# Entry of the expert blocks of a perceiver kernel: places found right after the ranks, first rows transposed inside the shared down product

## The chip, the cores and the metric

The kernel runs on one core of one Trainium2 chip. The metric is the device time of one execution in microseconds (us); lower is better. The engines are TensorE (PE, matrix products), VectorE (DVE), ScalarE (ACT), GpSimd (POOL) and SyncE (SP, which here only issues DMAs). Each works through its own list of instructions in order, and the engines are tied together by semaphores.

## The reference, cut to what matters

Three residual layers run over 4 x 128 tokens of width 512: a cross attention over 4 x 2048 context rows, a linear attention, and a mixture of experts. The change touches the third alone:

```python
flat = x.reshape(-1, 512)                                  # 512 tokens
shared = silu(flat @ sg) * (flat @ su) @ sd                # one expert for all tokens
probs = softmax(flat @ router_w)                           # 8 experts
topk_p, topk_i = top_k(probs, 2)
topk_p = topk_p / (sum(topk_p) + 1e-9)
h = silu(flat @ wg[e]) * (flat @ wu[e])                    # for each expert e
routed = sum over the two chosen e of topk_p * (h @ wd[e])
x = x + shared + routed
```

## The kernel before, in words

**Stages.** The first 1136 us of the span are the cross attention; the linear attention follows to about 1210; the rest is the mixture of experts. All the matrix products concerned are made in parts: a float32 operand is split in a high part (rounded by ScalarE to fp32r, `split_high`, `rows_high`) and a low part (the rest, by VectorE, `split_low`, `rows_low`), and `product` adds three products of parts. The last product of each expert block is plain float32.

**Shared expert.** TensorE makes gate and up for four groups `f` of 128 hidden columns (`gate_or_up`; 12 products of 512 columns each for gate and for up; group 0 is made in halves, with the router between them). ScalarE takes silu, VectorE multiplies (`hidden`, L1748), ScalarE takes the high part, VectorE the low part (`h_lo`, L1750). Then the shared down product runs over `t` = 0 to 3 and four batches: 48 products into the four banks of `ps_y`. VectorE adds the residual to each bank (`y`, L1760).

**Routing.** VectorE picks two experts for each token (`choose`); its last instruction releases `route_counted`. TensorE then counts, for each token, the tokens before it with the same expert (`rank_tokens`, L1803 to L1807). VectorE turns the ranks into row numbers (`find_places`, whose last instruction writes `pos`, L1718) and finds the expert of each extra block (`find_owners`). GpSimd waits for `pos` and issues eight indirect DMAs (L1564), which scatter the normalised tokens to `row_scratch`. When all eight have landed, SyncE loads the rows of block 0 and 1 (`load_rows`, L1527), and, behind them on its queue, weights.

**Expert blocks.** 15 blocks of 128 rows. Weights come as units of 1 MB (`unit_of(j, GATE)` = 3 + 2j, `unit_of(j, UP)` = 4 + 2j) into four buffers; the load of unit v waits until `split_low(v - 4)` is done. In block j TensorE transposes rows (`turn`, L1799, into `ps_rows`), ScalarE and VectorE split them, and TensorE makes gate, up, the transposes of the block before's `hidden` into `ps_turn`, and the block before's down (L1939). In the steady state the transposes stand between the products of gate and up, one after each three. The order of each engine's list is written by hand; the lists that matter are those of `run_dve` and `run_pe`.

**Order around the change.** On TensorE the ranks stand in the middle of the up product of group 1. On VectorE `split_low(2)` (the shared down weights) stands ahead of `hidden` of group 0, and `find_places` behind `h_lo` of group 0. On TensorE the transposes of block 0's rows stand behind the whole shared down product, and in block 1 the transposes of block 0's `hidden` stand between the gate products, so that the gate waits for `e_hidden_ready`.

Of the kernel before, what the change touches and what calls it, by code (L numbers as in the profile page):

```python
# [18 lines left out]
KT = DIM // P  # L19
# [1388 lines left out]
def experts(nc, d, keep):  # L1408
    with ExitStack() as ctx:
# [227 lines left out]
        def run_dve(dve):  # L1637
# [10 lines left out]
            def split_low(v):  # L1648
                dve.wait_ge(split_hi, v + 1)
                nc.vector.tensor_tensor(w_lo[v % 4], raw[v % 4], w_hi[v % 4].bitcast(F32), ALU.subtract).then_inc(split_lo, 1)  # L1650
# [46 lines left out]
            def find_places():  # L1697

                dve.wait_ge(route_products, 3)
                def seen(i):  # L1700
                    return extra[:, i, 4:4 + EXPERTS]
                nc.vector.tensor_copy(below[:], ps_count)
                link(nc.vector.tensor_scalar(count[:, 0, :], counts, P + 0.5, None, ALU.is_gt))
                link(nc.vector.scalar_tensor_tensor(count[:, 1, :], counts, 2 * P + 0.5, count[:, 0, :], ALU.is_gt, ALU.add))
                link(nc.vector.scalar_tensor_tensor(seen(0), counts, 3 * P + 0.5, count[:, 1, :], ALU.is_gt, ALU.add))
                for i, by in enumerate((1, 2, 4)):
                    link(nc.vector.tensor_tensor(seen(i + 1), seen(i), extra[:, i, 4 - by:4 - by + EXPERTS], ALU.add))
                link(nc.vector.tensor_tensor(count[:, 0, :], seen(3), seen(0), ALU.subtract))
                link(nc.vector.scalar_tensor_tensor(count[:, 1, :], count[:, 0, :], float(P), extra_at[:], ALU.mult, ALU.add))
                link(nc.vector.scalar_tensor_tensor(place[:], ranks, P - 0.5, count[:, 1, :].unsqueeze(1).to_broadcast([P, BATCH, EXPERTS]),  # L1710
                                                    ALU.is_gt, ALU.mult))
                link(nc.vector.tensor_tensor(place[:], ranks, place[:], ALU.add))
                link(nc.vector.tensor_tensor(place[:], place[:], starts[:].unsqueeze(1).to_broadcast([P, BATCH, EXPERTS]), ALU.add))
                for k in range(2):
                    part = nc.vector.tensor_tensor(spread[:, k], chosen[:, k], place[:], ALU.mult)
                link(part)
                link(nc.vector.tensor_reduce(pos_f[:], spread[:], AX_X, ALU.add))
                nc.vector.tensor_copy(pos[:], pos_f[:]).then_inc(pos_ready, 1)  # L1718

            def find_owners():  # L1720
                link(nc.vector.tensor_tensor(past[:], extra[:, 3, 4:4 + EXPERTS].unsqueeze(1).to_broadcast([P, EXTRAS, EXPERTS]),
                                             slots[:].unsqueeze(2).to_broadcast([P, EXTRAS, EXPERTS]), ALU.is_le))
                link(nc.vector.tensor_reduce(owner_f[:], past[:], AX_X, ALU.add))
                link(nc.vector.tensor_scalar(owner_f[:], owner_f[:], EXPERTS - 1.0, 1.0, ALU.min, ALU.add))
                nc.vector.tensor_copy(owner[:], owner_f[:]).then_inc(owner_ready, 1)
# [14 lines left out]

            shift_logits()
            choose()
            split_low(2)
            for f in range(KT):
                dve.wait_ge(silu_ready, f + 1)
                if f >= 2:
                    dve.wait_ge(h_lo_ready, f - 1)
                nc.vector.tensor_tensor(hidden[:, f % 2, :], ps_up[:, f % 2, :], silu[:, f % 2, :], ALU.mult).then_inc(hidden_ready, 1)  # L1748
                dve.wait_ge(h_hi_ready, f + 1)
                nc.vector.tensor_tensor(h_lo[:, f, :], hidden[:, f % 2, :], h_hi[:, f, :].bitcast(F32), ALU.subtract).then_inc(h_lo_ready, 1)  # L1750
                if f == 0:
                    find_places()
                    find_owners()
                if f == 1:
                    shares()
                    split_low(3)
            split_low(4)
            for b in range(BATCH):
                dve.wait_ge(shared_done, b + 1)
                nc.vector.tensor_tensor(y[:, b, :], ps_y[:, b, :], x3[:, b, :], ALU.add).then_inc(y_added, 1)  # L1760
            rows_low(0)

            for j in range(BLOCKS):
                if j + 1 < BLOCKS:
# [27 lines left out]
        def run_pe(pe):  # L1792
# [50 lines left out]
            fold_logits()  # L1843
            gate_or_up(0, UP, late, range(KT)).then_inc(gate_up_done, 1)
            gate_or_up(1, GATE, whole, range(KT))
            gate_or_up(1, UP, whole, range(KT // 2))
            rank_tokens()
            gate_or_up(1, UP, whole, range(KT // 2, KT)).then_inc(gate_up_done, 1)
            for f in range(2, KT):
                pe.wait_ge(hidden_ready, f - 1)  # L1850
                gate_or_up(f, GATE, whole, range(KT))
# [3 lines left out]
            pe.wait_ge(pos_ready, 1)  # L1855
            for t in range(KT):
                pe.wait_ge(h_lo_ready, t + 1)
                for b in range(BATCH):
                    cols = slice(b * P, (b + 1) * P)
                    mm = product(ps_y[:, b, :], (h_hi[:, t, cols], h_lo[:, t, cols]),  # L1860
                                 (w_hi[DOWN][:, t, :], w_lo[DOWN][:, t, :]), t == 0, t == KT - 1)
                    if t == KT - 1:
                        mm.then_inc(shared_done, 1)
# [17 lines left out]
                        mm.then_inc(late_done, 1)  # L1881


            pe.wait_ge(rows_landed[0], 16)
            for t in range(KT):
                tr = turn(ps_rows, rows[:, 0, :], t)
            tr.then_inc(rows_turned, 1)
            for j in range(BLOCKS + 1):
                if j < BLOCKS:
                    pe.wait_ge(rt_lo_ready, j + 1)  # L1890
                    if j >= 1:
                        pe.wait_ge(e_silu_ready, j)
                    v = unit_of(j, GATE)
                    pe.wait_ge(split_lo, v + 1)
                if j >= 1:
                    pe.wait_ge(e_hidden_ready, j)
                    if j >= 2:
                        pe.wait_ge(ht_ready, j - 1)
                for t in range(KT):
                    if j < BLOCKS:  # L1900
                        mm = product(ps_gate[:, 0, :], (rt_hi[:, j % 2, t, :], rt_lo[:, j % 2, t, :]),
                                     (w_hi[v % 4][:, t, :], w_lo[v % 4][:, t, :]), t == 0, t == KT - 1)
                    if j >= 1:
                        tr = turn(ps_turn, hidden[:, (j - 1) % 2, :], t)
                if j < BLOCKS:
                    mm.then_inc(gate_done, 1)
                if j >= 1:
                    tr.then_inc(h_turned, 1)
                if j < BLOCKS:
                    v = unit_of(j, UP)  # L1910
                    pe.wait_ge(split_lo, v + 1)
                    if j + 1 < BLOCKS:
                        pe.wait_ge(rows_landed[(j + 1) % 3], 16 * ((j + 1) // 3 + 1))
                    if j == 0:
                        for t in range(KT):
                            tr = turn(ps_rows, rows[:, 1, :], t)
                        tr.then_inc(rows_turned, 1)
                    for t in range(KT):
                        mm = product(ps_up[:, 0, :], (rt_hi[:, j % 2, t, :], rt_lo[:, j % 2, t, :]),
                                     (w_hi[v % 4][:, t, :], w_lo[v % 4][:, t, :]), t == 0, t == KT - 1)  # L1920
                        if 1 <= j and j + 1 < BLOCKS:
                            tr = turn(ps_rows, rows[:, (j + 1) % 3, :], t)
                    mm.then_inc(up_done, 1)
                    if 1 <= j and j + 1 < BLOCKS:
                        tr.then_inc(rows_turned, 1)
                if j >= 1:
                    m = j - 1
                    if j == 5:
                        turn_shares()
                    if j == BLOCKS:  # L1930
                        take_late(0)
                    pe.wait_ge(ht_ready, m + 1)
                    pe.wait_ge(down_landed[m % 3], 16 * (m // 3 + 1))
                    if m >= 2:
                        pe.wait_ge(y_copied, m - 1)
                    else:
                        pe.wait_ge(y_added, BATCH)
                    for t in range(KT):
                        mm = nc.tensor.matmul(ps_y[:, m % 2, :], ht[:, m % 2, t, :], down[m % 3][:, t, :],  # L1939
                                              start=(t == 0), stop=(t == KT - 1))  # L1940
                    mm.then_inc(e_down_done, 1)
# [174 lines left out]
```

## Time and profile before

| | |
|---|---|
| median of 3 runs | 1419.35 us (1419.01 to 1421.5) |
| the profiled execution | 1415.0 us, its span 1413.0 us |
| TensorE busy | 1371.8 us, 97% of the span, at a mean granted clock of 0.998 |
| VectorE, GpSimd, ScalarE busy | 852.9, 833.4, 794.6 us |
| DMA in the expert blocks | 360 to 367 GB/s in three slices of the page |

The span runs from the first to the last instruction of the profiled execution; the 2.0 us between it and the time of that execution lie outside. Matmuls are pipelined: a product of 512 columns is shown with 0.39 us, but the next one starts 0.23 us later, so distances between starts are the measure of TensorE's pace. A row that ends in brackets tells how long its engine was idle before it, and which instruction ended that.

### The profile page before, as it was taken

The numbers are of one execution on the slowest core, as the hardware profiler recorded it, in microseconds if no ns is written. First come the engines' busy times: TensorE is split into PE (matmuls) and PEld (weight loads), VectorE is DVE, ScalarE is ACT, GpSimd is POOL, SyncE is SP. The second block draws the span as 40 slices with busy tenths as digits, with TensorE's granted clock in tenths as the row PEclk, the third lists the DMA queues.
The fourth block names the chain that finished last, engine by engine and source line by source line (L and its number), as shares of the span: only waits on it lengthen the run. The fifth ranks groups of instructions, "written<-read, shape, count | busy, mean of one in ns | idle before, by whom it ended". The sixth has DMA issues, their size and how long they took to land. (4 is left out here: it accounts for less than half of the span.)

```text
span 1413.0 us, 23300 instructions
## 1 busy us (share of the span) xinstructions
PE 1371.8 (97%) x8766; PEld 1122.6 (79%) x8766; DVE 852.9 (60%) x1424; ACT 794.6 (56%) x1235; POOL 833.4 (59%) x721
## 2 busy tenths in 40 slices
PE   5899999999999999999999999999999899999998
PEld 3578888888888888888888888888888667766664
DVE  6455655666656556665665666556555657657564
ACT  3356656666665666666666666566655613245652
POOL 3267767777776777777777777677766525210002
PEclk9999999999999999999999999999999999999999
DMA  7567676666676666767666766666587635279994
GB/s 252 180 113 133 115 136 110 126 110 137 117 130 125 117 128 112 134 119 134 115 120 113 130 117 133 126 124 118 92 181 135 169 150 198 92 304 360 365 367 135
DMA packets 115230, 218.08 MB, mean 154 GB/s; under 512 B 13360, under 2 KB 49200, under 8 KB 108976
## 3 DMA queue, kind: packets, MB, share of 16 engines
q1 hardware_dynamic: 111968, 209.00, 65.8%
q0 software_dynamic: 1280, 4.20, 0.9%
q10 hardware_dynamic: 1872, 3.41, 0.6%
q8 instruction: 70, 1.15, 0.4%
q14 instruction: 40, 0.33, 0.1%
HBM read 132.67 MB, written 16.78 MB: 106 GB/s over the span
## 5 line engine op out<-in xcount | busy, mean ns | idle before, releaser
L608 POOL TENSOR_TENSOR p_parts<-probs,p_parts 128x512 fp32r<-128x512 f32 x256 | 340.6, 1349 | 248.3 <-ACT p_parts L666 248.3
L666 ACT ACTIVATE p_parts<-probs 128x512 fp32r<-128x512 f32 x256 | 147.7, 624 | 237.5 <-PE banks L976 237.5
L792 DVE TENSOR_TENSOR probs<-banks,probs 128x1024 f32<-128x1024 f32 x128 | 156.7, 1225 | 146.0 <-ACT probs L672 146.0
L696 ACT ACTIVATE probs<-probs 128x1024 f32<-128x1024 f32 x128 | 135.9, 1062 | 140.3 <-POOL probs L615 140.3
L928 PE MATMUL banks<-wv_hi,x_hi 128*128 128x512 f32 x512 | 207.4, 405 | 4.9 <-PEq L170 4.9
L929 PE MATMUL banks<-wv_lo,x_hi 128*128 128x512 f32 x512 | 202.0, 394 | 0.0
L943 PE MATMUL banks<-x_hi,wk_hi 128*128 128x512 f32 x512 | 201.8, 394 | 0.0
L930 PE MATMUL banks<-wv_hi,x_lo 128*128 128x512 f32 x512 | 200.8, 392 | 0.0
L945 PE MATMUL banks<-x_hi,wk_lo 128*128 128x512 f32 x512 | 199.7, 390 | 0.0
L944 PE MATMUL banks<-x_lo,wk_hi 128*128 128x512 f32 x512 | 199.5, 390 | 0.0
L972 PE MATMUL banks<-p_parts,v_hi 128*65 128x128 f32 x1024 | 191.8, 224 | 0.0
L976 PE MATMUL banks<-p_parts,v_hi 128*65 128x128 f32 x1024 | 191.1, 224 | 0.0
L974 PE MATMUL banks<-p_parts,v_lo 128*64 128x128 f32 x1024 | 191.0, 223 | 0.0
L615 POOL TENSOR_SCALAR probs<-probs 128x1024 f32<-128x1024 f32 x128 | 156.8, 1225 | 15.9 <-DVE probs L792 12.0
L912 PE MATMUL banks<-queries,keys 128*128 128x256 f32 x1024 | 149.2, 288 | 0.8 <-DMA keys<-wo_room 0.8
L974 PEld LDWEIGHTS banks<-p_parts,v_lo 128*64 128x64 f32 x1024 | 139.1, 136 | 11.8 <-issue 0.6
L972 PEld LDWEIGHTS banks<-p_parts,v_hi 128*65 128x65 f32 x1024 | 139.7, 136 | 5.3 <-issue 0.5
L976 PEld LDWEIGHTS banks<-p_parts,v_hi 128*65 128x65 f32 x1024 | 139.4, 136 | 0.0
L672 ACT ACTIVATE probs<-banks 128x1024 f32<-128x1024 f32 x128 | 128.8, 1006 | 4.7 <-PE banks L912 4.7
L912 PEld LDWEIGHTS banks<-queries,keys 128*128 128x128 f32 x1024 | 129.7, 189 | 1.6 <-DMA keys<-wo_room 1.5
L930 PEld LDWEIGHTS banks<-wv_hi,x_lo 128*128 128x128 f32 x512 | 96.7, 189 | 21.6
L928 PEld LDWEIGHTS banks<-wv_hi,x_hi 128*128 128x128 f32 x512 | 97.1, 190 | 20.0 <-issue 5.7
(307 smaller groups left out, 2676.8 us busy)
## 6 DMA issues: line engine op xcount, KB each, us to landing
queries<-q_scratch SPq DMA_DIRECT2D x256, 128.0 KB, 6.5
keys<-wo_room SPq DMA_DIRECT2D x128, 256.0 KB, 5.6
keys<-turned_odd SPq DMA_DIRECT2D x128, 256.0 KB, 5.6
row_room<-in_ctx SPq DMA_DIRECT2D x64, 256.0 KB, 6.4
wo_room<-in_down SPq DMA_DIRECT2D x10, 1024.0 KB, 8.4
late_room<-in_gate SPq DMA_DIRECT2D x8, 1024.0 KB, 7.9
gate_raw<-in_up SPq DMA_DIRECT2D x8, 1024.0 KB, 7.2
up_raw<-in_gate SPq DMA_DIRECT2D x7, 1024.0 KB, 7.9
```

The lines of the kernel that those rows point to most:

```text
L608: nc.gpsimd.tensor_tensor(p_parts[:, 1, j, :], probs[:, pair % 2, j, :], p_parts[:, 0, j, :].bitcast(F32), ALU.subtract).then_inc(p_lo_rea ...
L615: nc.gpsimd.tensor_scalar(mine, mine, CLIP / SCALE, -CLIP / SCALE, ALU.min, ALU.max).then_inc(clipped, 1)
L912: mm = nc.tensor.matmul(ps_s[:, j, i], keys[:, slot, 2 * (pair % 2) + j, i * P:(i + 1) * P], queries[:, pair % QUERY_SLOTS, j], start=True ...
L928: nc.tensor.matmul(out, x_hi[:, buf, k, cols], wv_hi[:, k, heads], start=(k == 0), stop=False)
L929: nc.tensor.matmul(out, x_hi[:, buf, k, cols], wv_lo[:, k, heads], start=False, stop=False)
L930: mm = nc.tensor.matmul(out, x_lo[:, buf, k, cols], wv_hi[:, k, heads], start=False, stop=(k == KT - 1))
L943: nc.tensor.matmul(ps_k, wk_hi[:, k, cols], x_hi[:, buf, k, :], start=(k == 0), stop=False)
L944: nc.tensor.matmul(ps_k, wk_hi[:, k, cols], x_lo[:, buf, k, :], start=False, stop=False)
L945: mm = nc.tensor.matmul(ps_k, wk_lo[:, k, cols], x_hi[:, buf, k, :], start=False, stop=(k == KT - 1))
L972: nc.tensor.matmul(sums[:, j, :], v_hi[:, i, 2 * m + j, :], p_parts[:, 0, j, cols], start=(i == 0), stop=False)
L974: nc.tensor.matmul(sums[0:DHEAD, j, :], v_lo[:, i, 2 * m + j, :], p_parts[:, 0, j, cols], start=False, stop=False)
L976: mm = nc.tensor.matmul(sums[:, j, :], v_hi[:, i, 2 * m + j, :], p_parts[:, 1, j, cols], start=False, stop=(i == ROW_TILES - 1))
```

## The change

VectorE: `find_places` moves from behind `h_lo` of group 0 to ahead of it, right behind `hidden`; `split_low(2)` moves from ahead of the loop to behind `find_owners`; `rows_low(0)` moves from behind the four additions to `y` to ahead of them. TensorE: the ranks move from the middle of the up product of group 1 to ahead of it; the transposes of block 0's rows, with their wait, move from behind the shared down product to ahead of its last quarter (`t` = 3); in block 1 the transposes of `hidden` stand behind the 12 gate products, with the wait for `hidden`, and not between them. No instruction is added or dropped.

```diff
             shift_logits()
             choose()
-            split_low(2)
             for f in range(KT):
...
                 nc.vector.tensor_tensor(hidden[:, f % 2, :], ps_up[:, f % 2, :], silu[:, f % 2, :], ALU.mult).then_inc(hidden_ready, 1)
+                if f == 0:
+                    find_places()
                 dve.wait_ge(h_hi_ready, f + 1)
                 nc.vector.tensor_tensor(h_lo[:, f, :], hidden[:, f % 2, :], h_hi[:, f, :].bitcast(F32), ALU.subtract).then_inc(h_lo_ready, 1)
                 if f == 0:
-                    find_places()
                     find_owners()
+                    split_low(2)
...
             split_low(4)
+            rows_low(0)
             for b in range(BATCH):
                 dve.wait_ge(shared_done, b + 1)
                 nc.vector.tensor_tensor(y[:, b, :], ps_y[:, b, :], x3[:, b, :], ALU.add).then_inc(y_added, 1)
-            rows_low(0)
...
             gate_or_up(1, GATE, whole, range(KT))
-            gate_or_up(1, UP, whole, range(KT // 2))
             rank_tokens()
-            gate_or_up(1, UP, whole, range(KT // 2, KT)).then_inc(gate_up_done, 1)
+            gate_or_up(1, UP, whole, range(KT)).then_inc(gate_up_done, 1)
...
             for t in range(KT):
                 pe.wait_ge(h_lo_ready, t + 1)
+                if t == KT - 1:
+                    pe.wait_ge(rows_landed[0], 16)
+                    for i in range(KT):
+                        tr = turn(ps_rows, rows[:, 0, :], i)
+                    tr.then_inc(rows_turned, 1)
                 for b in range(BATCH):
...
-            pe.wait_ge(rows_landed[0], 16)
-            for t in range(KT):
-                tr = turn(ps_rows, rows[:, 0, :], t)
-            tr.then_inc(rows_turned, 1)
             for j in range(BLOCKS + 1):
...
-                if j >= 1:
+                if j >= 2:
                     pe.wait_ge(e_hidden_ready, j)
-                    if j >= 2:
-                        pe.wait_ge(ht_ready, j - 1)
+                    pe.wait_ge(ht_ready, j - 1)
                 for t in range(KT):
...
-                    if j >= 1:
+                    if j >= 2:
                         tr = turn(ps_turn, hidden[:, (j - 1) % 2, :], t)
+                if j == 1:
+                    pe.wait_ge(e_hidden_ready, 1)
+                    for t in range(KT):
+                        tr = turn(ps_turn, hidden[:, 0, :], t)
```

## Rows read from the trace of the kernel before

**Rows 1.** Page, part 1: busy time (share of the span) and instructions of each engine.
```profile
PE 1371.8 (97%) x8766; PEld 1122.6 (79%) x8766; DVE 852.9 (60%) x1424; ACT 794.6 (56%) x1235; POOL 833.4 (59%) x721
```

**Rows 2.** TensorE in time, shared down to block 1: start, duration, line, count, [idle before].
```profile
1236.67 0.39 PE L1794 MATMUL ps_y<-w_hi,wk_hi 128*128 128x512 f32 x1
...
1244.83 0.39 PE L1794 MATMUL ps_y<-w_hi,wk_hi 128*128 128x512 f32 x1
...
1248.80 0.66 PE L1799 MATMUL ps_gate<-ident,row_room 128*128 128x128 f32 x4 [1.08 <-DMA row_room<-row_scratch]
1250.86 0.50 PE L1794 MATMUL ps_gate<-w_hi,rt_hi 128*128 128x512 f32 x1 [1.41 <-DVE rt_lo L1654]
...
1253.76 0.60 PE L1799 MATMUL ps_gate<-ident,row_room 128*128 128x128 f32 x4
...
1254.43 0.40 PE L1795 MATMUL ps_up<-x_hi,rt_hi 128*128 128x512 f32 x1
...
1256.76 0.40 PE L1796 MATMUL ps_up<-x_hi,rt_lo 128*128 128x512 f32 x1
1258.10 0.47 PE L1794 MATMUL ps_gate<-x_lo,rt_hi 128*128 128x512 f32 x1 [0.95 <-DVE hidden L1772]
...
1261.33 0.48 PE L1794 MATMUL ps_up<-w_hi,rt_hi 128*128 128x512 f32 x1
```

**Rows 3.** SyncE's DMA issues in time, 1224 to 1255 us.
```profile
1224.57 0.33 SPq L1517 DMA_DIRECT2D down_raw<-in_up  x1
1246.13 0.80 SPq L1527 DMA_DIRECT2D row_room<-row_scratch  x2
...
1254.29 0.33 SPq L1517 DMA_DIRECT2D up_raw<-in_gate  x1
```

**Rows 4.** GpSimd in time: four of the eight scatters.
```profile
1230.57 1.20 POOL L1564 DMA_INDIRECT row_scratch<-x_norm,pos  x1 [21.44 <-DVE pos L1718]
...
1233.58 2.71 POOL L1564 DMA_INDIRECT row_scratch<-x_norm,pos  x1 [0.30 <-issue]
1236.59 0.96 POOL L1564 DMA_INDIRECT row_scratch<-x_norm,pos  x1 [0.30 <-issue]
...
1241.98 1.90 POOL L1564 DMA_INDIRECT row_scratch<-x_norm,pos  x1 [0.30 <-issue]
```

**Rows 5.** VectorE in time, 1221 to 1260 us.
```profile
1221.77 0.57 DVE L1685 TENSOR_TENSOR before<-before,both 128x8 f32<-128x8 f32 x3
...
1224.46 0.69 DVE L1748 TENSOR_TENSOR hidden<-ps_up,silu 128x512 f32<-128x512 f32 x1
...
1226.45 0.28 DVE L1702 COPY below<-ps_y 128x128 f32<-128x128 f32 x1
...
1229.51 0.17 DVE L1718 CAST pos<-pos_f 128x8 int32<-128x8 f32 x1
...
1233.16 2.29 DVE L1650 TENSOR_TENSOR w_lo<-late_room,w_hi 128x2048 fp32r<-128x2048 f32 x1
...
1236.75 0.69 DVE L1750 TENSOR_TENSOR wk_hi<-hidden,wk_hi 128x512 fp32r<-128x512 f32 x1 [0.70 <-ACT wk_hi L1604]
...
1257.87 2.28 DVE L1650 TENSOR_TENSOR w_lo<-down_raw,w_hi 128x2048 fp32r<-128x2048 f32 x1
```

**Rows 6.** TensorE in time around the ranks and at the start of group 3.
```profile
1223.38 0.31 PE L1803 MATMUL ps_y<-before,all_ones 128*128 128x40 f32 x2
...
1223.96 0.48 PE L1794 MATMUL ps_up<-xt_hi,x_lo 128*128 128x512 f32 x1
...
1231.10 0.50 PE L1794 MATMUL ps_gate<-xt_hi,x_hi 128*128 128x512 f32 x1
```

**Rows 7.** ScalarE in time: silu of group 0.
```profile
1222.08 0.60 ACT L1602 ACTIVATE silu<-ps_gate 128x512 f32<-128x512 f32 x1
```

**Rows 8.** Windows: PE, PEld, DVE, ACT, POOL busy (count), clock, DMA share, GB/s.
```profile
1262.00:1272.00 10.00, 10.00 (x43) 6.60 (x42) 4.71 (x5) 6.13 (x8) 0.00 (x0) 1.00 1.00 393
```

**Rows 9.** Page, part 6: a kind of weight load, count, size, median us to landing.
```profile
late_room<-in_down SPq DMA_DIRECT2D x5, 1024.0 KB, 8.9
```

## Prediction

> **What bounds the kernel now.** I read the page first: TensorE is busy for 97% of the span [rows 1], so time comes only from stretches where TensorE stands, or from work taken off it. The change touches the passage from the shared expert to the first two blocks, so I then read TensorE in order of time there [rows 2]. The shared down product's last quarter starts at 1244.83; the quarters before it took (1244.83 - 1236.67) / 36 = 0.227 us a product, so its 12 products free TensorE at 1244.83 + 2.72 = 1247.55. Block 0's gate starts at 1250.86. Between them lie a wait for the loaded rows (to 1248.80), four transposes, and a wait for ScalarE's and VectorE's split of them. A second wait stands before block 1's gate: the last up product of block 0 starts at 1256.76 and keeps TensorE 0.23 us, the next product comes at 1258.10, released by `hidden`.
>
> Who is late? SyncE issues the row load at 1246.13 [rows 3], when the eight scatters have landed; the last scatter ran on GpSimd from 1241.98 to 1243.88 [rows 4], and the first began at 1230.57, 0.89 us after the end of `pos` at 1229.68 [rows 5]. So the chain is places, eight scatters, landing, load, transposes, split, gate; it starts on VectorE, where `split_low(2)` stands ahead of it.
>
> **When `pos` comes after the change.** `choose` ends at 1222.34 (1221.77 + 0.57) [rows 5]. silu of group 0 ends at 1222.68 [rows 7], so `hidden` starts at 1222.71, where it started at 1224.46 behind `split_low(2)`. It takes 0.69 us, so the places start at 1223.4. The ranks now start when `choose` has ended, near 1222.40; they keep TensorE 0.58 us (1223.38 to 1223.96) [rows 6], and with some 0.16 us of drain (0.39 shown against 0.23 of pace) they are done by 1223.15, in time. The places take 1229.68 - 1226.45 = 3.23 us: `pos` at 1226.63, and the first scatter 0.89 us later at 1227.5, 3.1 us earlier.
>
> **What the scatters meet.** They are not of one length: 0.96 us alone, 2.71 when one starts under VectorE's `split_low(3)` (1233.16 to 1235.45) [rows 4, 5]. That one ends at 1236.29, 0.84 us after VectorE's operation; so I take: a scatter that starts under an operation with both inputs in SBUF ends 0.84 us after it. The one at 1236.59, 0.16 us before `h_lo` starts at 1236.75, is not held: 0.96. GpSimd needs 0.30 us between two. Now `split_low(2)` lies inside: `h_lo` of group 0 follows the places at about 1226.6, `find_owners` takes four small operations of some 0.2 us, so `split_low(2)`, 2.29 us as `split_low(3)`, runs from about 1227.9 to 1230.2. The list: scatter 1 from 1227.5 to 1228.5; 2 from 1228.8, held to 1231.0; 3 from 1231.3, with `h_lo` of group 1 starting 0.16 us behind it (the same distance behind a long split as in the pair at 1236.59 and 1236.75), to 1232.2; 4 to 1233.5; 5 held by `split_low(3)`, now 1232.9 to 1235.1, to 1236.0; 6 to 1237.2; 7 to 1238.5; 8 from 1238.8 to 1239.8, ahead of `split_low(4)`, which held the eighth before. From the last scatter's end to the first transpose was 1248.80 - 1243.88 = 4.92 us, so the rows are there at 1244.7.
>
> Whether a scatter holds VectorE in turn is rival 4: `h_lo` at 1236.75 starts inside one and still takes 0.69 us, so I take no.
>
> **The sum, in us of TensorE.**
> - Ranks ahead of the up product: six products of 0.227 stood before 1223.38, so TensorE is there at 1222.02 and waits to 1222.40, +0.38. But before, TensorE lost time at group 3 waiting for `hidden` of group 1: its first product came at 1231.10 and was 0.11 longer than its fellows (0.50, 0.39), so it counts as 1231.21 [rows 2, 6]. Counted in products (0.1 for the slow one behind the ranks, as before), the new order reaches it at 1231.27, with `hidden` done by 1230.9. The wait only takes the other's place: 0.06 lost.
> - Transposes in the shared down: the last quarter comes at 1244.83 + 0.06 = 1244.9, the rows at 1244.7: no stall, by 0.2. The four cost 1254.43 - 1253.76 - 0.23 = 0.44 including the slower product behind them, as between gate and up of block 0. The split takes 1.4 us behind them (the 1.41 of idle before 1250.86), and 2.72 us of products cover it. Cost 0.44.
> - The old gap: 1247.55 to 1250.86, plus 0.10 for the slow first product (0.50 against 0.40): 3.41 gained. The new gate starts at 1248.06.
> - Block 1's gate without the wait for `hidden`: 1256.99 to 1258.10, plus 0.08 for the slow product: 1.19 gained. `hidden` needs about 0.8 us after up and is covered by 2.8 us of gate; the transposes cost the same 0.44 grouped as spread.
> - What is late next: `split_low(6)`, behind `hidden` on VectorE, ended at 1257.87 + 2.28 = 1260.15, 3.39 us after the last up product's start. Block 1's up now comes 0.23 + 12 x 0.233 + 0.36 = 3.39 us after it. A tie: between 0 and 0.3 (semaphore and an uncovered weight load); I take 0.15.
>
> Nothing else is uncovered. `h_lo` of group 0 is 0.7 us later, needed only at 1236.7. `split_low(2)` ends at 1230.2 instead of 1224.5, also needed at 1236.7, but on SyncE the load of unit 6 waits for it and goes from 1224.57 [rows 3] to 1230.2; even a load of 8.9 us [rows 9] lands by 1239.1, and ScalarE splits it only behind silu of block 0, whose gate ends at 1248.06 + 2.8. `rows_low(0)` ends near 1244.9 + 0.4 + 1.4 = 1246.7; the four additions behind it take 0.7 each and `split_low(5)` 2.3, so that ends near 1251.8, before block 1's gate at 1254.1.
>
> Sum: 3.41 - 0.44 - 0.06 + 1.19 - 0.15 = **3.95 us**. Behind block 1 each engine's order is as before and starts that much earlier. The profiled execution takes 1415.0 (span 1413.0 and 2.0 around it): 1411.05 after. The median of the runs is 4.35 above it; I subtract the same there: **1415.4**.
>
> **The rivals.**
> 1. *The scatters end little or no earlier.* For: one more long split now lies in their way, and three starts clear an `h_lo` by 0.16 us only. If the eighth is caught by `h_lo`, it ends at 1240.5 and TensorE stands 0.5: gain 3.4. If the third is caught, the list slips by one to 1241.0: stall 1.0, gain 2.9. If both, the eighth falls under `split_low(4)` and ends near 1243.9 as now: stall 3.9, gain about 0, 1419.3. This is also the case in which the change does not do what it says. Against: the same distances gave no hold in the trace before.
> 2. *The weight loads pace the blocks and take it back.* For: the DMA share in the blocks is 1.00 at 393 GB/s [rows 8]. The load of unit 9 waits for `split_low(5)`, which ends near 1251.8 where the load was issued at 1254.29 [rows 3]: it starts only 2.5 us earlier, so the gain would be 2.5, 1416.9. Against: ScalarE, which takes the loads, shows no wait for one there, and block 0 to 1 TensorE's only waits are the two above.
> 3. *Slower: TensorE holds the down product for the rows.* The wait now stands ahead of 2.72 us of ready products. Gate starts 3.16 us after the rows (0.44 + 2.72) where it started 2.06 after. If the rows come at 1248.80 as before, that loses 1.1 and block 1 returns 1.0: nothing. It decides from 1248.9 on; measurably (2.8 us slower) from 1251.7. The mechanism would be unit 6's megabyte, now sent amid the scatters on the same 16 DMA engines, delaying the last landing by 7 us. A whole load lands in 8.9 us and starts 8.6 us before the last scatter: unlikely. 1422.3.
> 4. *Scatters hold VectorE.* The first scatter (1227.5 to 1228.5) would keep `split_low(2)` back by 0.6 us, `hidden` of group 1 would end at 1231.5 and cost TensorE 0.25, and the second scatter's end and the rows would slip by 0.6, of which 0.2 are spare: gain 3.95 - 0.25 - 0.4 = 3.3, 1416.05. Against: the 0.69 us at 1236.75. The Trainium skill speaks for it (SBUF — State Buffer, Who interferes with whom): a VectorE instruction with two SBUF inputs contends with a GpSimd instruction that reads SBUF, and whoever issues first holds the shared port for its whole length, while the other blocks. The trace bears this out for GpSimd behind VectorE, with 2.71 us against 0.96, and not for VectorE behind GpSimd.
>
> **Chances.** Forecast, gain 2.9 to 4.2: 0.61. Rival 4, on the same side: 0.05. Rival 1 beyond that, gain 0 to 2.8: 0.17. Rival 2: 0.12. Rival 3: 0.05, not all of it measurable. 0.2% is 2.8 us, about what a measurement can tell from no change: faster 0.67, same 0.29, slower 0.04. Range: the largest gain (4.2) gives 1415.2, and the runs shown spread 2.5 us, so 1413.8 below; above to a gain of 0.7, 1418.7, which leaves out the worst of rival 1 and rival 3.
>
> **What would show it.** First scatter near 1227.5, a long one second and fifth, the last ending near 1239.8; row load issued near 1242.0; transposes in the down product at 1244.9 with no idle ahead of them; no idle from 1231 to the gate at 1248.1; block 1's up near 1257.4, where it was 1261.33 [rows 2]. A wait for `row_room` ahead of the last quarter would be rival 1 or 3; a wait of ScalarE on a weight load, rival 2. The prediction fails if a held scatter costs more than I read, or if `split_low(6)` comes later than the tie.

## The result, and the profile after

| | before | after |
|---|---|---|
| median of 6 runs each (three of those before are the ones shown ahead of the prediction) | 1421.3 us (1419.01 to 1422.24) | 1413.37 us (1411.95 to 1416.8) |
| ratio after / before, 95% interval | | 0.9954 [0.9938, 0.997] |
| profiled execution, its span | 1415.0, 1413.0 us | 1412.55, 1410.5 us |
| TensorE busy, mean granted clock | 1371.8 us, 0.998 | 1373.5 us, 0.999 |

The kernel is faster, by 0.46% in this timing and by 0.33% in each of two later ones (below): some 4.7 to 6.5 us where the forecast was 3.95. The ratios here and below are the recorded ones, with their intervals; they differ somewhat from the quotients of the medians beside them (here 0.9944), and by the medians the three timings give 7.9, 5.9 and 4.7 us. One run of the kernel before, in the last timing but one below, took 2373.95 us; it moves no median by more than 0.1 us and is in no count of clocks.

Spans of single executions don't tell the size. The profiled one after is 2.5 us shorter, and its earlier part, where no line was changed, brings it 1.31 us later to the router. So I measure a **passage** in each trace: from the router's first product to block 0's first down product. Every changed line runs inside it. TensorE in order of time after the change (start, us, engine, line, operation, out<-in; the words in brackets are idle time and its releaser):

```profile
1214.71 1.09 PE L1825 MATMUL ps_y<-xt_hi,router_parts 128*16 128x512 f32 x4
...
1223.71 0.41 PE L1804 MATMUL ps_y<-before,all_ones 128*128 128x40 f32 x2 [0.22 <-DVE before L1685]
...
1232.69 0.39 PE L1795 MATMUL ps_gate<-xt_hi,x_hi 128*128 128x512 f32 x1
...
1246.30 0.60 PE L1800 MATMUL ps_gate<-ident,row_room 128*128 128x128 f32 x4
1246.65 0.48 PE L1795 MATMUL ps_y<-w_hi,wk_hi 128*128 128x512 f32 x1
...
1249.51 0.39 PE L1795 MATMUL ps_gate<-w_hi,rt_hi 128*128 128x512 f32 x1
...
1255.30 0.40 PE L1797 MATMUL ps_up<-x_hi,rt_lo 128*128 128x512 f32 x1
1255.53 0.40 PE L1795 MATMUL ps_gate<-x_lo,rt_hi 128*128 128x512 f32 x1
...
1258.33 0.60 PE L1800 MATMUL ps_up<-ident,hidden 128*128 128x128 f32 x4
1258.74 0.50 PE L1795 MATMUL ps_up<-w_hi,rt_hi 128*128 128x512 f32 x1
```

Read it against [rows 2]. The turns (the transposes) of the rows have no bracket any more: they stand at 1246.30, inside the down product, and the next product follows 0.35 us later. Block 0's gate starts at 1249.51 without idle, and block 1's gate 0.23 us behind the last up product, where 1.34 us lay between them. From 1224 to 1260 no bracket is left. Block 0's first down product starts at 1262.07, so the passage takes 47.36 us where it took 51.23 (1213.40 to 1264.63), **3.87 us less**. From there to the first product of the last block's down it is 137.12 us after and 137.02 before: 0.1 us at most is given back later.

GpSimd's scatters after the change, whole, in order of time, to be read with [rows 4]:

```profile
1228.76 1.20 POOL L1564 DMA_INDIRECT row_scratch<-x_norm,pos  x1 [18.32 <-DVE pos L1718]
1230.26 2.01 POOL L1564 DMA_INDIRECT row_scratch<-x_norm,pos  x1 [0.30 <-issue]
1232.57 0.96 POOL L1564 DMA_INDIRECT row_scratch<-x_norm,pos  x1 [0.30 <-issue]
1233.83 0.96 POOL L1564 DMA_INDIRECT row_scratch<-x_norm,pos  x1 [0.30 <-issue]
1235.09 2.18 POOL L1564 DMA_INDIRECT row_scratch<-x_norm,pos  x1 [0.30 <-issue]
1237.58 0.96 POOL L1564 DMA_INDIRECT row_scratch<-x_norm,pos  x1 [0.30 <-issue]
1238.84 0.96 POOL L1564 DMA_INDIRECT row_scratch<-x_norm,pos  x1 [0.30 <-issue]
1240.10 0.96 POOL L1564 DMA_INDIRECT row_scratch<-x_norm,pos  x1 [0.30 <-issue]
```

VectorE and SyncE in order of time, the operations that answer to [rows 5] and [rows 3]:

```profile
1224.03 0.69 DVE L1747 TENSOR_TENSOR hidden<-ps_up,silu 128x512 f32<-128x512 f32 x1 [0.37 <-ACT silu L1602]
...
1227.69 0.17 DVE L1718 CAST pos<-pos_f 128x8 int32<-128x8 f32 x1
...
1229.15 2.28 DVE L1650 TENSOR_TENSOR w_lo<-down_raw,w_hi 128x2048 fp32r<-128x2048 f32 x1
...
1234.15 2.29 DVE L1650 TENSOR_TENSOR w_lo<-late_room,w_hi 128x2048 fp32r<-128x2048 f32 x1
```

```profile
1231.46 0.33 SPq L1517 DMA_DIRECT2D down_raw<-in_up  x1
1242.83 0.80 SPq L1527 DMA_DIRECT2D row_room<-row_scratch  x2
```

`pos` ends at 1227.86. The second and the fifth scatter start under the two long splits (1229.15 to 1231.43, 1234.15 to 1236.44) and are long; the other six are not. The last ends at 1241.06 and the load is issued 1.77 us later.

### The profile page after: what moved, and what is told of

It is laid out like the page before. It is cut to its first block and busy times, and to the rows that moved or that the text cites. A ratio compares the mean times of both kernels' runs of the same rounds, so it can differ in the third digit from the quotient of the medians.

```text
span 1410.5 us, 23300 instructions
## 1 busy us (share of the span) xinstructions
PE 1373.5 (97%) x8766; PEld 1123.6 (80%) x8766; DVE 852.3 (60%) x1424; ACT 794.7 (56%) x1235; POOL 832.3 (59%) x721
## 3 DMA queue, kind: packets, MB, share of 16 engines
q10 hardware_dynamic: 1872, 3.41, 0.6%
```

## The experiments

Two questions were open. Does the gain lie in the passage alone, each part of it by the mechanism that the prediction names (the local theory), or do the timed runs, which show more, have another source besides? And which of the rivals would have come true with another arrangement? All times of a passage are from one profile each; where TensorE's clock holds at the entry they repeat to within 0.1 us (51.23, 51.22, 51.28, 51.25 before; 47.36 three times after).

**The kernel before, unchanged, against itself.** No edit.

> The kernel before, unchanged, timed against itself. Measure in the trace: the passage, from the router's first product (L1824, ps_y from xt_hi and router_parts) to the first down product of block 0 (L1939); 51.23 us in the kernel before (1213.40 to 1264.63), 47.36 in the changed one (1214.71 to 1262.07). Theory L (the gain is the 3.9 us of the passage; what the timed ratio of 0.9954 shows beyond 0.9972 is scatter between executions): the passage is 51.2 again within 0.1, the ratio lies between 0.998 and 1.002, and where the span differs from 1413.0 it does so ahead of the passage. Theory E (the change also saves 2 to 3 us outside the passage): the ratio is 1.000 within 0.001 and the spans agree with those of before.

Median 1421.6 us of 12 runs against 1420.7 of 33, ratio 1.0006 [0.9991, 1.0022]. Its passage is 51.22 us, though its span (1414.6) is 1.6 us longer than the first profile's. The difference of these two executions therefore lies outside the passage. Whole runs scatter over some 9 us (1415.5 to 1424.87), and two profiles can't tell where all of that arises.

**The changed kernel, a second time** (on the same chip as the one above and the next two). No edit.

> The changed kernel once more. Theory L: passage 47.4, ratio near 0.997 (3.9 us). Theory E: ratio near 0.995 again, and a stretch outside the passage that is 2 to 3 us shorter than in the unchanged kernel of this call.

1414.85 us of 10 runs, ratio 0.9967 [0.9952, 0.9981]; passage 47.36 us again. The interval holds the passage's 3.87 us (0.9973).

**Only the places move** (places behind `hidden` of group 0, ranks ahead of group 1's up, `split_low(2)` into the loop):

```diff
             choose()
-            split_low(2)
...
+                if f == 0:
+                    find_places()
...
                 if f == 0:
-                    find_places()
                     find_owners()
+                    split_low(2)
...
-            gate_or_up(1, UP, whole, range(KT // 2))
             rank_tokens()
-            gate_or_up(1, UP, whole, range(KT // 2, KT)).then_inc(gate_up_done, 1)
+            gate_or_up(1, UP, whole, range(KT)).then_inc(gate_up_done, 1)
```

> Only the places early: VectorE's find_places ahead of h_lo, split_low(2) behind find_owners, the ranks ahead of the up product. The transposes stay behind the shared down product and block 1 is as before. By my steps the rows are there before the down product ends, the transposes follow it without a wait, and the split waits for the additions to y: gate of block 0 some 1.1 us earlier, passage 50.1. Rival (early places alone pay nearly everything, the place of the transposes is a detail): 2.5 us or more, passage 48.7 or less.

Passage 50.06 us, 1.17 gained; ratio 0.9979 [0.9966, 0.9992]. TensorE in order of time:

```profile
1252.33 0.60 PE L1800 MATMUL ps_gate<-ident,row_room 128*128 128x128 f32 x4
1254.34 0.50 PE L1795 MATMUL ps_gate<-w_hi,rt_hi 128*128 128x512 f32 x1 [1.41 <-DVE rt_lo L1654]
```

The wait for the rows, 1.08 us in [rows 2], is gone, and the split's 1.41 us stays. So early places alone are worth the one wait and little more.

**Only the turns move** (inside the shared down product, with `rows_low(0)` ahead of the additions; places as before):

```diff
+            rows_low(0)
             for b in range(BATCH):
...
-            rows_low(0)
...
+                if t == KT - 1:
+                    pe.wait_ge(rows_landed[0], 16)
+                    for i in range(KT):
+                        tr = turn(ps_rows, rows[:, 0, :], i)
+                    tr.then_inc(rows_turned, 1)
...
-            pe.wait_ge(rows_landed[0], 16)
-            for t in range(KT):
-                tr = turn(ps_rows, rows[:, 0, :], t)
-            tr.then_inc(rows_turned, 1)
```

> Only the transposes of block 0's rows, with their wait, ahead of the last quarter of the down product, and rows_low(0) ahead of the additions; places, ranks and block 1 as before. By my steps TensorE stands some 3.9 us ahead of the last quarter until the rows land, then needs 0.44 + 2.72 us to the gate: about 1.0 us lost, passage 52.2. Rival (the wait costs the same wherever it stands): passage 51.2.

Passage 54.53 us: a loss of 3.3, where 1.0 had been worked out. TensorE in order of time, and then windows (us, busy time and count of PE, PEld, DVE, ACT, POOL, granted clock, DMA share, GB/s):

```profile
1253.28 1.09 PE L1799 MATMUL ps_gate<-ident,row_room 128*128 128x128 f32 x4 [3.62 <-DMA row_room<-row_scratch]
```

```profile
1249.60:1253.30 3.70, 0.08 (x2) 0.05 (x1) 0.00 (x0) 0.00 (x0) 0.00 (x0) 0.77 0.61 191
1253.30:1255.00 1.70, 1.70 (x6) 1.53 (x7) 0.00 (x0) 0.59 (x2) 0.00 (x0) 0.50 0.96 396
1255.00:1257.00 2.00, 2.00 (x6) 1.59 (x5) 1.38 (x3) 1.81 (x2) 0.00 (x0) 0.50 1.08 438
1257.00:1259.00 2.00, 2.00 (x7) 1.53 (x7) 1.35 (x2) 0.00 (x0) 0.00 (x0) 0.64 0.95 393
```

This is rival 3 made true: the rows land at 1253.28, 35.24 us behind the router (35.40 before), and TensorE holds the down product for them, 3.62 us. The clock fell within that idle time (0.77 as a mean of it) and stayed at 0.50, which is 1.2 GHz, for some 5 us of work (1.7 + 2 + about 1.4 in the three windows): that is about the 2.3 us more. By this one profile the two parts need each other. The timed ratio, 1.0007 [0.999, 1.0023], doesn't show the passage's loss: 3.3 us is 0.23%, at the interval's edge. Whether the clock falls there in every run isn't known. No run leaves `rows_low(0)` behind the additions, so what its place is worth isn't measured by itself.

**Only block 1's turns of `hidden` move** (grouped behind the gate):

```diff
-                    if j >= 1:
+                    if j >= 2:
                         tr = turn(ps_turn, hidden[:, (j - 1) % 2, :], t)
+                if j == 1:
+                    pe.wait_ge(e_hidden_ready, 1)
+                    for t in range(KT):
+                        tr = turn(ps_turn, hidden[:, 0, :], t)
```

> Only block 1's transposes of hidden behind its gate products, the rest as before. By my sum 1.19 - 0.15 = 1.04 us gained: no idle ahead of block 1's gate, a stall of 0 to 0.3 us ahead of its up, passage 50.2. Rival (split_low(6) is late by more than the tie and gives the wait back): passage 51.0 or more.

Passage 50.19 us, 1.04 gained, as the sum's 1.19 less the tie's 0.15 wants; ratio 0.9997 [0.9984, 1.0009]. A gain of 1.0 us can't be seen in timed runs; its share, 0.07%, lies well inside the interval.

**The changed kernel with `split_low(2)` left ahead of the loop**:

```diff
+            split_low(2)
             for f in range(KT):
...
-                    split_low(2)
```

> The changed kernel with split_low(2) left where it was, ahead of the loop: the places come 1.8 us later, but no long split of VectorE lies in the first scatters' way. By my model of the scatters (held only when one starts under a VectorE operation with both inputs in SBUF) one hold of about 1.05 us falls away and the last scatter ends 0.8 us later than in the changed kernel; the rows then land about when TensorE asks for them, stall 0 to 0.2, passage 47.4 to 47.6. Rival (the scatters follow the places, whatever VectorE does meanwhile): rows 1.8 us later, stall about 1.0, passage 48.4.

Passage 47.51 us; ratio 0.9972 [0.9959, 0.9984]. GpSimd, three of its scatters in order of time, and TensorE:

```profile
1234.42 1.20 POOL L1564 DMA_INDIRECT row_scratch<-x_norm,pos  x1 [20.06 <-DVE pos L1718]
...
1238.47 2.27 POOL L1564 DMA_INDIRECT row_scratch<-x_norm,pos  x1 [0.30 <-issue]
...
1244.84 0.96 POOL L1564 DMA_INDIRECT row_scratch<-x_norm,pos  x1 [0.30 <-issue]
```

```profile
1250.33 0.63 PE L1800 MATMUL ps_gate<-ident,row_room 128*128 128x128 f32 x4
```

Its passage starts at 1218.62, 3.91 us later than in the first profile after, so the first scatter is 1.75 us later and the last only 0.83 later: one long scatter instead of two makes up the rest. TensorE is 0.12 us late at the turns. Delaying the long split is thus worth 0.15 us. Most comes from the places ahead of `h_lo`: the last scatter ends 27.18 us behind the router here, 26.35 in the changed kernel, and 30.48 before.

**An attempt at more** (the changed kernel, with the ranks behind the first quarter of group 1's up product, and `late_shares` cut into a batch a block for blocks 1 to 4 where it stood whole in block 3):

```diff
+            gate_or_up(1, UP, whole, range(KT // 4))
             rank_tokens()
-            gate_or_up(1, UP, whole, range(KT)).then_inc(gate_up_done, 1)
+            gate_or_up(1, UP, whole, range(KT // 4, KT)).then_inc(gate_up_done, 1)
...
-                if j == 3:
-                    late_shares()
+                if 1 <= j <= BATCH:
+                    late_shares(j - 1)
```

> The changed kernel with two more edits: the ranks stand behind the first quarter of the up product of group 1 (so that TensorE need not stand for the counts), and VectorE makes the late shares of one batch in each of blocks 1 to 4 and not of all four in block 3. Expected: passage 47.1 (0.3 less), the step between the down products of blocks 3 and 4 10.75 us and not 11.12, together about 0.6 us against the changed kernel, under what the timed runs resolve. Rival: the later ranks make the places later, TensorE stands at group 3 or ahead of the transposes, and the passage is 47.4 or more.

Passage 47.35 us, a miss: no wait stands before the ranks now, but the places come later, and with them `hidden` of group 1, which ends at 1234.46, and the scatters. TensorE in order of time at group 3 and ahead of the turns, and GpSimd's eighth scatter:

```profile
1234.51 0.50 PE L1797 MATMUL ps_gate<-xt_hi,x_hi 128*128 128x512 f32 x1
...
1248.04 0.39 PE L1799 MATMUL ps_y<-w_hi,wk_hi 128*128 128x512 f32 x1
1248.52 0.63 PE L1802 MATMUL ps_gate<-ident,row_room 128*128 128x128 f32 x4
```

```profile
1242.55 1.30 POOL L1564 DMA_INDIRECT row_scratch<-x_norm,pos  x1 [0.30 <-issue]
```

The passage starts at 1216.97. Group 3 takes back some 0.2 us, a late start and slow first products, and the shared down product still starts 0.28 us earlier in the passage than in the first profile after (23.14 us behind the router against 23.42), which is what was expected. It is lost ahead of the turns. The first scatter starts 0.17 us later in the passage, and the eighth now starts under an `h_lo` (1242.33 to 1243.02), ends 0.83 us after it and takes 1.30 us: the last end comes 26.88 us behind the router against 26.35. TensorE, whose last product before the turns is done at about 1248.27 (1248.04 + 0.23), starts them at 1248.52. So TensorE stands about 0.25 us for the rows: the stated rival, by that case of the prediction's rival 1 in which the eighth scatter is caught. The second part holds: from block 3's first down product to block 4's it is 10.73 us (11.12 in the profile after). Router to last down product is 184.10 against 184.48 us. That is too little for timed runs: ratio 0.9972 [0.9962, 0.9983].

**Does idle time at the entry lower the clock?** In the timed runs of the kernel before, the mean granted clock is 0.993 or less in 14 of 33 and, timed against itself there, 6 of 12, and in 5 of 27, 3 of 14 and 6 of 17 of the later timings; with the turns of the rows alone it is so in 4 of 12, with block 1's turns alone in 2 of 10. In the 61 runs of the four kernels with the early places (the changed one in three timings, the places alone, and the two variants) it never is. One kernel tries the idea: before, with nine products that nothing reads in the two entry gaps:

```diff
+            def fill(n):
+                for i in range(n):
+                    nc.tensor.matmul(ps_gate[:, 0, :], xt_hi[:, i % KT, 0:P], xt_hi[:, i % KT, :], start=True, stop=True)
+
+            fill(4)
             pe.wait_ge(rows_landed[0], 16)
...
             tr.then_inc(rows_turned, 1)
+            fill(5)
```

> The kernel before with nine products that nobody reads, put in its two entry gaps: four of 512 columns ahead of the wait for the rows, five between the transposes and block 0's gate (0.9 and 1.15 us of TensorE, written to ps_gate and overwritten by the gate). The order of everything else is as before, so block 0's gate starts at most 0.1 us later and the passage stays at 51.2 to 51.4. Theory C: the entry gaps of the kernel before sometimes cost it TensorE's clock for a stretch: of its timed runs 14 of 33 and 5 of 27 have a mean granted clock of 0.993 or less, and on the first chip these take 1422.6 us where the others take 1418.6; none of 49 runs with the gap closed or shortened (after, again, places, split_ahead, spread) is that low. By it no run of this kernel is at 0.993 or less, and its mean is 1 to 2 us under that of the kernel before. Rival (the low clock comes from elsewhere, and the changed kernel was lucky or is spared for another reason): a fifth to a half of the runs are at 0.993 or less and the ratio is 1.000.

Passage 51.39 us, so the gaps stay as long and are filled but for 0.29 and 0.26 us. No run of 11 has the low mean clock, against 3 of 14 of the kernel before beside it; at a rate of 3 in 14 that happens by chance about once in fourteen, so it isn't shown that the filling did it. And the median is 1418.5 against 1417.93 of 15, ratio 1.0001 [0.9988, 1.0014]: the 1 to 2 us expected didn't come, a miss.

**The kernel before in three more profiles**, to look for a low clock at the entry. No edit.

> The kernel before, one profile. By theory C, with a chance of a fifth to a half: a stretch at half clock that begins at the entry of block 0 (windows between 1247 and 1262 us), some 4 us of TensorE time lost there, passage near 55. Rival: a low clock, where there is one, lies elsewhere.

> As the profile before it: the kernel before once more, for a profile in which the mean granted clock is 0.993 or less.

> As the two before it: the kernel before once more, for a profile in which the mean granted clock is 0.993 or less.

Two show none there (passages 51.28 and 51.25 us, times 1418.37 and 1413.89). The third does: 1419.22 us, passage 52.87, which is 1.65 more than the unchanged kernel's 51.22, though not the 55 expected of such a case. The mean clocks of the three are 0.996, 0.998 and 0.994, so none is one of the runs at 0.993 or less that were sought. The third's TensorE in order of time, and its windows:

```profile
1251.77 0.65 PE L1799 MATMUL ps_gate<-ident,row_room 128*128 128x128 f32 x4 [1.17 <-DMA row_room<-row_scratch]
1253.84 0.50 PE L1794 MATMUL ps_gate<-w_hi,rt_hi 128*128 128x512 f32 x1 [1.41 <-DVE rt_lo L1654]
```

```profile
1250.00:1252.00 2.00, 0.83 (x5) 0.41 (x4) 1.33 (x2) 0.00 (x0) 0.00 (x0) 1.00 0.92 292
1252.00:1254.00 2.00, 0.59 (x5) 0.35 (x4) 0.69 (x1) 1.54 (x2) 0.00 (x0) 1.00 0.79 283
1254.00:1256.00 2.00, 2.00 (x7) 1.62 (x8) 1.11 (x1) 0.86 (x1) 0.00 (x0) 0.72 0.97 319
1256.00:1258.00 2.00, 2.00 (x6) 1.54 (x6) 1.18 (x1) 0.00 (x0) 0.00 (x0) 0.50 1.02 411
1258.00:1260.00 2.00, 2.00 (x12) 1.58 (x11) 0.39 (x1) 1.50 (x3) 0.00 (x0) 0.92 1.00 418
```

The clock falls when the work is back, not in the gaps: PE is busy for the whole of 1256 to 1258 and half as fast. The idle times are those of the other profiles, where the clock stayed at 1.00. So the old gaps can be followed by a loss of 1.65 us more, in one of six profiles that have them (the kernel before five times, and the one with block 1's turns alone).

The clock falls outside the passage too. From 1115 to 1120 us, long before the first changed line, its mean is 0.66 in the first and the third of these three profiles, and 1.00 in the first profiles before and after. A run's mean clock therefore doesn't tell whether the entry's clock fell.

**The changed kernel, a third time.** No edit.

> The changed kernel a third time, for the size of the timed gain. Profiles so far give 3.87 us in the passage, and 1.65 us more against an execution of the kernel before whose TensorE falls to half clock at the entry (one of six profiles with the old entry). Theory L with that stretch now and then: a ratio between 0.9960 and 0.9973 (5.6 to 3.9 us), passage 47.4, no window under a granted clock of 0.99 between the router and block 1. Theory E (6.5 us, as first timed): 0.9954 or less.

1414.74 us of 12 runs against 1419.46 of 17, ratio 0.9967 [0.9951, 0.9983]; passage 47.36. The windows of its profile, from ahead of the router to the first blocks:

```profile
1205.00:1212.00 7.00, 5.50 (x22) 2.88 (x20) 5.01 (x12) 1.08 (x2) 1.56 (x2) 1.00 0.39 163
1212.00:1220.00 8.00, 7.61 (x43) 6.33 (x43) 2.29 (x4) 1.64 (x3) 0.00 (x0) 0.79 0.00 0
1220.00:1240.00 20.00, 19.78 (x102) 16.60 (x102) 15.41 (x61) 6.64 (x10) 7.22 (x5) 1.00 0.26 80
1240.00:1260.00 20.00, 20.00 (x93) 16.41 (x92) 11.74 (x13) 10.64 (x10) 2.95 (x4) 1.00 0.83 320
```

From 1240 to 1260 its clock is 1.00 and PE has no idle time. The 0.79 at 1212 to 1220 is over when the passage starts: the router's first product comes at 1217.51, and from 1217.50 the clock is 1.00. The profile of the filled gaps has 0.79 in the same window, so it isn't a matter of the changed kernel alone.

## Why the prediction was right, point by point

**The sum.** 3.95 us was forecast, 3.87 is the passage's. Its terms, with what the first profile after shows (times of after less the 1.31 by which its passage starts later):

| term | forecast | measured |
|---|---|---|
| old gap, first product included | +3.41 | +3.41, all of it gone |
| ranks | -0.06 | -0.17 |
| turns in the down product | -0.44 | -0.48 |
| block 1's gate | +1.19 | +1.20 |
| tie with `split_low(6)` | -0.15 | -0.06 |
| rest, to block 0's down | 0 | -0.03 |

The ranks' term comes from group 3's gate: forecast 1231.27, found 1232.69 - 1.31 = 1231.38, 0.17 behind the old count of 1231.21. The products of the ranks take 1224.40 - 1223.71 = 0.69 us where I had 0.58 (the slow product behind them is counted apart in both); the wait itself is 0.38 as forecast (1223.33 to 1223.71, of which the row shows 0.22 as idle). The turns' term is what is left of block 0's gate, 2.66 us earlier, plus 0.10 for its quicker first product: 3.41 - 0.17 - 2.76 = 0.48. Block 1's gate is then 3.88 us earlier; with the slow product there (0.08) the second term is 3.88 - 2.76 + 0.08 = 1.20. The tie came: `split_low(6)` starts at 1256.41, takes 2.28 and ends 0.05 us before the up product at 1258.74, which is 3.90 earlier than in [rows 2], so 0.06 is what it cost.

**The scatters.** The list was right: the second and fifth held, the other six not, the last ended at 1239.75 in the times of before (forecast 1239.8). The hold rule, an end 0.84 us after VectorE's operation, gives 1231.43 + 0.84 = 1232.27, and the scatter ends at 1230.26 + 2.01 = 1232.27; for the fifth it gives 1237.28, found 1237.27. The load was even issued some 0.5 us earlier than forecast (1242.83 - 1.31 against 1242.0).

**The rivals.** The first two fell on the profile after: no scatter is caught by `h_lo` (in the attempt at more the eighth is), and with 137.12 us from block 0 to the last down product the weight loads took nothing back; unit 6 was issued at 1231.46, as the step had it (1230.2 + 1.31). Rival 3's mechanism is real, as the turns alone showed, and was dearer there than I had priced it, for the clock fell within the wait; in the changed kernel the rows were there in time. Rival 4: `split_low(2)` starts at 1229.15, inside the first scatter (1228.76 to 1229.96), and takes 2.28 us, so VectorE isn't held. The Trainium skill (SBUF — State Buffer, Who interferes with whom) has a VectorE instruction with two SBUF inputs contend with a GpSimd instruction that reads SBUF, and says that issue order decides who blocks; that the first holds the port for its whole length it says of VectorE's two-port modes. The runs agree for GpSimd behind VectorE (2.01 and 2.18 us against 0.96 in the changed kernel), and not for VectorE behind this kind of GpSimd instruction (2.28 us, its usual length).

**What it missed.** The absolute time: 1415.4 us was the median shown less 3.95, and the first timing after gave 1413.37, 0.4 under the range's low end of 1413.8, in a series in which the kernel before had 1421.3 itself. By its ratio the forecast (0.9972) lies just outside [0.9938, 0.997]; in both repetitions, at 0.9967, it lies inside. The step that fell short is that the runs differ by the passage alone. Runs of the kernel before with a mean clock of 0.993 or less took 3 to 5 us longer than its other runs (1422.6 against 1418.6 on the chip of the second timing), and the changed kernel never ran so. Against those others alone it gains 3.7 and 3.3 in the two repetitions (1418.6 to 1414.9, 1417.8 to 1414.55, means), about the passage. That picks runs by what happened to them. The one fall at the entry that a profile of the kernel before caught cost 1.65 us, in an execution at a mean clock of 0.994, and falls outside the passage lower the mean too; so it is a reading, not a proof. How often the entry's clock falls in timed runs stays open, and so does what makes the low-clock runs long; with the gaps filled no run of 11 was that low, and the median was no shorter.

## What to carry to other kernels

When an engine is 97% busy, list its few waits, and for each what is late behind it; then move the start of the late chain ahead of longer work that nobody needs soon, and put its end inside work that covers what still follows. Do both together: the turns inside the product without the earlier places lost 3.3 us in their profile, some 2.3 of them by the lowered clock, and the earlier places without the turns gained 1.2. For a change of a few us in 1400, measure one passage that holds every changed line, from trace to trace: where the clock held it repeated within 0.1 us, and whole runs scattered by 9.

## What the runs showed of the hardware that was not expected

- An idle stretch can cost more than its length: in the one profile with 3.62 us of idle time the granted clock fell within it, and some 5 us of work behind it ran at 0.50. Two gaps of 1.17 and 1.41 us were followed by a stretch at 0.50 in one profile; in the five others, with gaps of 1.07 to 1.14 and 1.41 us, by none. What decides isn't shown.
- A scatter that starts under a VectorE operation with two inputs in SBUF ends 0.83 to 0.85 us after it, unless it has ended by itself: 2.71, 2.01, 2.18 and 2.27 us against 0.96 under the long splits, 1.29 under an `h_lo` in the kernel before. A VectorE operation that starts well inside a scatter keeps its length (2.28 us). There is an exception, in the kernel before and every other profile with the old places: a scatter that starts 0.02 to 0.03 us behind `split_low(4)` isn't held, and the split takes 2.34 to 2.35 us instead of 2.28 to 2.29. VectorE and GpSimd before:

```profile
1240.70 2.34 DVE L1650 TENSOR_TENSOR x_hi<-gate_raw,x_hi 128x2048 fp32r<-128x2048 f32 x1 [1.12 <-ACT x_hi L1585]
1240.72 0.96 POOL L1564 DMA_INDIRECT row_scratch<-x_norm,pos  x1 [0.30 <-issue]
```
